# A retention and scan pipeline: the masked state update held in PSUM, three state slots, another order of steps

## The diff under test

`kvmask` is dropped: the masked outer products are written into PSUM bank 2. `retain` gets three slots, indexed by the running number of the tile. Both updates of a chunk follow the masking directly; the first scores of a chunk, which write banks 1 and 2, wait for the second update. The lists of steps of all engines are laid out anew; those of TensorE and parts of those of VectorE and GpSimd are shown, those of ScalarE and of the DMAs are left out. ScalarE's list begins at another point of the cycle and has one step more.

```diff
--- before.py
+++ after.py
@@ -163,7 +163,7 @@
         hid_scale = sb("hid_scale", [P, HT])
         wide_ints = sb("wide_ints", [P, 4])
         wide_flag = sb("wide_flag", [P, 1], I32)
-        retain = sb("retain", [P, TT, FT, P])
+        retain = sb("retain", [P, 3, FT, P])
         hstate = sb("hstate", [P, NS, FT])
...
@@ -229,7 +229,6 @@
         kdec = sb("kdec", [P, TT, D])
         vpad = sb("vpad", [P, TT, HEADS // 2, 3 * DH])
         vtok = vpad[:].rearrange("p t j (s e) -> p t j s e", s=3)[:, :, :, 0:3:2, :]
-        kvmask = sb("kvmask", [P, TT, FT, P])
         probs = sb("probs", [P, 4, 512])
         squares = probs[:, 1, :]
         hid = sb("hid", [P, HT, T])
@@ -406,7 +405,7 @@
 
             if f == 0 and pair == 0:
                 pe.wait_ge(g_gated, c + 1)
-                pe.wait_ge(k_decayed, TT * c + 2)
+                pe.wait_ge(state_ready, TT * (c + 1))
             else:
                 pe.wait_ge(probs_made, 8 * c + 4 * f + 2 * pair)
             for t in range(TT):
@@ -429,7 +428,7 @@
                         pe.wait_ge(cleared, 1)
                 tok = slice(t * P, (t + 1) * P)
                 for g in range(FT):
-                    last = nc.tensor.matmul(banks[0][:, g * T + t * P:g * T + (t + 1) * P], retain[:, t, g, :],
+                    last = nc.tensor.matmul(banks[0][:, g * T + t * P:g * T + (t + 1) * P], retain[:, (TT * c + t) % 3, g, :],
                                             qTd[:, g, tok], start=t == 0 and g == 0, stop=False,
                                             skip_group_check=True)
             last.then_inc(states_read, 1)
...
@@ -823,22 +822,21 @@
         def dve_outer(dve, c):
             mask = const("headmask").unsqueeze(1).to_broadcast([P, TT * FT, P])
             dve.wait_ge(outer_made, c + 1)
-            nc.vector.tensor_tensor(kvmask[:].rearrange("p t f e -> p (t f) e"),
+            dve.wait_ge(k_decayed, TT * (c + 1))
+            nc.vector.tensor_tensor(banks[2][:].rearrange("p (g e) -> p g e", e=P),
                                     banks[0][:].rearrange("p (g e) -> p g e", e=P), mask,
                                     ALU.mult).then_inc(outer_masked, 1)
 
         @per_chunk
         def dve_carry(dve, c, t):
-
+            g = TT * c + t
             dve.wait_ge(outer_masked, c + 1)
-            if t == TT - 1:
-                dve.wait_ge(states_read, c + 1)
-                dve.wait_ge(state_ready, TT * c + t)
-            else:
-                after(dve, state_ready, TT * c)
+            after(dve, states_read, c)
+            after(dve, state_ready, g)
             for f in range(FT):
-                last = nc.vector.scalar_tensor_tensor(retain[:, (t + 1) % TT, f, :], retain[:, t, f, :],
-                                                      const("chunkdecay")[:, f:f + 1], kvmask[:, t, f, :],
+                o = (t * FT + f) * P
+                last = nc.vector.scalar_tensor_tensor(retain[:, (g + 1) % 3, f, :], retain[:, g % 3, f, :],
+                                                      const("chunkdecay")[:, f:f + 1], banks[2][:, o:o + P],
                                                       ALU.mult, ALU.add)
             last.then_inc(state_ready, 1)
 
...
             pe_keys_values(pe, i, 0)
             pe_gate_up(pe, i - 1, f1, 4, True)
+            pe_down(pe, i - 1, f1, 1)
+            pe_norm_turn(pe, i - 3, n5)
             pe_keys_values(pe, i, 1)
-            pe_down(pe, i - 1, f1, 1)
             pe_gate_up(pe, i - 1, f1, 5, True)
+            pe_gate_up(pe, i - 3, f3, 0, low)
             pe_down(pe, i - 1, f1, 2)
-            pe_scan_skip(pe, i - 2)
-            pe_gate_up(pe, i - 3, f3, 0, low)
+            pe_gate_up(pe, i - 3, f3, 1, low)
             pe_down(pe, i - 1, f1, 3)
-            pe_gate_up(pe, i - 3, f3, 1, low)
             pe_down(pe, i - 1, f1, 4)
             pe_down(pe, i - 1, f1, 5)
+            pe_outer(pe, i)
+            pe_scan_skip(pe, i - 2)
+            pe_gate_up(pe, i - 3, f3, 2, low)
+            pe_collect(pe, i - 2, 0)
             pe_gates(pe, i)
-            pe_collect(pe, i - 2, 0)
-            pe_gate_up(pe, i - 3, f3, 2, low)
-            pe_outer(pe, i)
             pe_gate_up(pe, i - 3, f3, 3, low)
             pe_collect(pe, i - 2, 1)
-            pe_scores(pe, i, 0, 0)
             pe_gate_up(pe, i - 3, f3, 4, low)
             pe_norm_turn(pe, i - 1, n3)
+            pe_scores(pe, i, 0, 0)
             pe_states(pe, i)
             pe_gate_up(pe, i - 3, f3, 5, low)
             pe_scores(pe, i, 0, 1)
...
             pe_down(pe, i - 3, f3, 0)
-            pe_collect(pe, i - 2, 2)
             pe_gate_up(pe, i - 1, f2, 0, low)
-            pe_gate_up(pe, i - 1, f2, 1, low)
             pe_down(pe, i - 3, f3, 1)
             pe_down(pe, i - 3, f3, 2)
+            pe_collect(pe, i - 2, 2)
+            pe_down(pe, i - 3, f3, 3)
+            pe_gate_up(pe, i - 1, f2, 1, low)
             pe_values(pe, i, 0)
             pe_scores(pe, i, 1, 0)
             pe_gate_up(pe, i - 1, f2, 2, low)
-            pe_down(pe, i - 3, f3, 3)
+            pe_collect(pe, i - 2, 3)
+            pe_gate_up(pe, i - 1, f2, 3, low)
             pe_scores(pe, i, 1, 1)
-            pe_gate_up(pe, i - 1, f2, 3, low)
-            pe_collect(pe, i - 2, 3)
             pe_down(pe, i - 3, f3, 4)
+            pe_gate_up(pe, i - 1, f2, 4, low)
             pe_down(pe, i - 3, f3, 5)
-            pe_gate_up(pe, i - 1, f2, 4, low)
             pe_values(pe, i, 1)
             pe_gate_up(pe, i - 1, f2, 5, low)
+            pe_down(pe, i - 1, f2, 0)
             pe_group_var(pe, i)
             pe_collect(pe, i - 2, 4)
-            pe_down(pe, i - 1, f2, 0)
             pe_down(pe, i - 1, f2, 1)
             pe_down(pe, i - 1, f2, 2)
             pe_down(pe, i - 1, f2, 3)
...
             dve_up(dve, i - 5, f3, 1)
-            dve_scan(dve, i - 4, 5)
-            dve_gates(dve, i - 2)
             dve_outer(dve, i - 2)
+            dve_carry(dve, i - 2, 0)
+            dve_carry(dve, i - 2, 1)
             dve_gate(dve, i - 5, f3, 2)
             dve_up(dve, i - 5, f3, 2)
-            dve_carry(dve, i - 2, 0)
+            dve_scan(dve, i - 4, 5)
             dve_gate(dve, i - 5, f3, 3)
+            dve_gates(dve, i - 2)
+            dve_up(dve, i - 5, f3, 3)
+            if i == 3:
...
+            dve_norm_stats(dve, i - 3, n4)
             if i == 2:
                 dve_weights(dve, 6)
-            dve_norm_stats(dve, i - 3, n4)
             dve_project(dve, i - 2)
             dve_norm_stats(dve, i - 2, n2)
             dve_scan(dve, i - 4, 14)
...
             dve_scan(dve, i - 4, 15)
...
+            dve_state_inputs(dve, i - 3)
             dve_norm_stats(dve, i, n1)
-            dve_state_inputs(dve, i - 3)
-            if i == 2:
-                dve_wide(dve, 1)
-            dve_carry(dve, i - 2, 1)
-            dve_steps_size(dve, i - 3)
             dve_gate(dve, i - 2, f1, 0)
             dve_up(dve, i - 2, f1, 0)
-            dve_scan_back(dve, i - 4)
-            dve_norm_stats(dve, i - 4, n5)
...
+            dve_gate(dve, i - 2, f1, 1)
+            dve_steps_size(dve, i - 3)
+            dve_scan_back(dve, i - 4)
...
         def pool_step(pool, i):
+            pool_collect(pool, i - 3, 2)
+            if i == 2:
+                pool_wide_spread(pool)
+            pool_drive(pool, i - 3, 4)
+            pool_collect(pool, i - 3, 3)
             pool_drive(pool, i - 3, 5)
             pool_collect(pool, i - 3, 4)
-            if i == 2:
-                pool_wide_spread(pool)
             pool_drive(pool, i - 3, 6)
+            pool_norm_stats(pool, i, n1)
+            pool_drive(pool, i - 3, 7)
             pool_collect(pool, i - 3, 5)
-            pool_drive(pool, i - 3, 7)
-            pool_collect(pool, i - 3, 6)
-            pool_norm_stats(pool, i, n1)
             pool_norm_stats(pool, i - 2, n4)
             pool_norm_stats(pool, i - 1, n2)
+            pool_collect(pool, i - 3, 6)
             pool_norm_split(pool, i - 2, n4)
             pool_norm_split(pool, i - 1, n2)
```

More of the change, by code:

```diff
@@ L1114, in act_first @@
             act_weights(act, 1)
+            act_tables(act)
             act_weights(act, 2)
-            act_tables(act)
             act_weights(act, 3)
@@ L1120, in act_step @@
         def act_step(act, i):
+            act_keys_values(act, i - 1, 1)
+            act_gate_up(act, i - 4, f3, 1)
+            act_decay(act, i - 3, 4)
+            act_gate_up(act, i - 4, f3, 2)
+            act_decay(act, i - 3, 5)
+            if i == 2:
+                act_weights(act, 8)
+            act_norm_apply(act, i - 2, n3)
+            if i == 1:
+                act_weights(act, 6)
+            act_gates(act, i - 1)
+            act_gate_up(act, i - 4, f3, 3)
+            act_decay(act, i - 3, 6)
+            act_norm_turn(act, i - 2, n3)
+            act_gate_up(act, i - 4, f3, 4)
+            act_decay(act, i - 3, 7)
+            act_gate_up(act, i - 4, f3, 5)
```

(149 more changed lines are left out.)

1 line of the change is left out of this document (removed).

## The program it belongs to

```python
x = x + _L0_attn_a_ref(_layernorm(x), ...)   # retention, 16 heads of 16
x = x + _L0_ffn_ref(_layernorm(x), ...)      # integer weights with scales
x = x + _L0_attn_b_ref(_layernorm(x), ...)   # selective scan, 16 states per feature
x = x + _L0_ffn_ref(_layernorm(x), ...)
# the part of the retention that the change acts on:
scores = jnp.einsum('bhsd,bhtd->bhst', q, k) * Dm[None]   # Dm: gamma ** (s - t), causal
ret = jnp.einsum('bhst,bhtd->bhsd', scores, v)
```

## The kernel as it stood

| | before |
|---|---|
| median of 3 runs | 704.22 us (704.14 to 708.88) |
| profiled execution, own time | 706.26 us |
| span of its records | 703.8 us |
| PE busy | 584.3 us (83%) |
| PEld busy | 525.3 us (75%) |
| DVE busy | 533.6 us (76%) |
| POOL busy | 411.1 us (58%) |
| ACT busy | 378.2 us (54%) |
| mean granted TensorE clock | 0.922 |

### Its profile

How to read it: one execution, slowest core, us unless ns; L and a number is a source line. 1 busy time by engine, 2 the same in 40 slices (tenths; PEclk the granted TensorE clock), 3 DMA queues, 4 the chain that set the end, 5 groups by cost and what they waited for, 6 DMA issues and landing times.

```text
span 703.8 us, 11941 instructions
## 1 busy us (share of the span) xinstructions
PE 584.3 (83%) x4384; PEld 525.3 (75%) x4384; DVE 533.6 (76%) x1065; ACT 378.2 (54%) x747; POOL 411.1 (58%) x358
## 2 busy tenths in 40 slices
PE   0474799796989997999799989998999888945637
PEld 0453789696969986998699879987998786944526
DVE  3664665389869996999699969996899679856733
ACT  3422524564567546864776468546854665445411
POOL 0300201366767776777677767776777569848940
PEclk9975799797999999999999999999999999986958
DMA  8600000041003211421132112211320132212300
GB/s 315 216 1 0 1 1 1 13 128 72 31 5 116 65 58 34 107 76 53 40 97 86 44 48 93 90 32 45 94 89 32 47 93 89 76 55 97 83 22 15
DMA packets 26923, 46.83 MB, mean 67 GB/s; under 512 B 2800, under 2 KB 9456, under 8 KB 26736
## 3 DMA queue, kind: packets, MB, share of 16 engines
q1 hardware_dynamic: 26864, 46.05, 20.3%
HBM read 43.68 MB, written 2.36 MB: 65 GB/s over the span
## 4 chain that ended last, share of the span: by engine, by line
PE 61%; DVE 13%; ACT 8%; POOL 8%; issue 5%; DMA 3%; SPq 2%; POOLq 0%; DVEq 0%; ACTq 0%
PE bank L302 30%; PE bank L354 14%; PE bank L506 5%; PE bank L417 4%; POOL hbuf L990 3%; PE bank L444 3%; POOL hbuf L978 3%; DVE n_stats L716 2%; DVE hbuf L922 2%; PE bank L320 2%; DMA dn_int<-w_dn_dram 2%; ACT gated L744 2%; SPq L1003 2%; ACT bank L646 1%; POOL n_rstd L951 1%
## 5 line engine op out<-in xcount | busy, mean ns | idle before, releaser
L922 DVE TENSOR_TENSOR_SCAN hbuf<-bank,hstate,hbuf 128x256 f32<-128x256 f32 x256 | 177.5, 734 | 42.2 <-ACT bank L646 41.0
L978 POOL TENSOR_TENSOR hbuf<-du,b_rep 128x1024 f32<-128x1024 f32 x64 | 151.8, 2378 | 46.1 <-PE bank L506 40.5
L646 ACT ACTIVATE bank<-delta,a_neg 128x256 f32<-128x256 f32 x256 | 111.6, 469 | 87.8 <-DVE hbuf L922 87.8
L990 POOL TENSOR_TENSOR hbuf<-hbuf,c_rep 128x1024 f32<-128x1024 f32 x64 | 152.1, 2377 | 5.2
L302 PE MATMUL bank<-in_f_hi,gu_hi 128*128 128x256 f32 x384 | 108.5, 310 | 6.4 <-DVE hid L774 4.8
L951 POOL TENSOR_TENSOR n_rstd<-n_var,cst 128x2 f32<-128x2 f32 (+1 forms) x40 | 31.1, 778 | 129.5 <-DVE n_var L721 91.2
L302 PE MATMUL bank<-in_f_lo,gu_hi 128*128 128x256 f32 x384 | 98.7, 285 | 0.0
L354 PE MATMUL bank<-dn_int,hid 128*128 128x256 f32 x384 | 89.6, 381 | 0.7 <-issue 0.7
L506 PE MATMUL bank<-cst,hbuf 128*128 128x128 f32 x512 | 75.5, 297 | 10.9 <-POOL hbuf L990 10.9
L564 ACT ACTIVATE hid<-bank,gate_half 128x256 f32<-128x256 f32 x96 | 45.2, 471 | 73.1 <-PE bank L302 71.3
L302 PEld LDWEIGHTS bank<-in_f_hi,gu_hi 128*128 128x128 f32 x384 | 74.2, 193 | 13.7 <-DVE hid L774 7.2
(11 more groups left out here) (155 smaller groups left out, 1305.8 us busy)
## 6 DMA issues: line engine op xcount, KB each, us to landing
c_rep<-bc_dram SPq DMA_DIRECT2D x64, 256.0 KB, 3.6
b_rep<-bc_dram SPq DMA_DIRECT2D x64, 256.0 KB, 3.4
xr<-x_dram SPq DMA_DIRECT2D x8, 256.0 KB, 5.8
out_dram<-xr SPq DMA_DIRECT2D x8, 256.0 KB, 2.2
raw_w<-w_dram SPq DMA_DIRECT2D x2, 768.0 KB, 11.9
raw_gu<-w_gu_dram SPq DMA_DIRECT2D x2, 768.0 KB, 12.8
raw_qkvg<-w_qkvg_dram SPq DMA_DIRECT2D x2, 512.0 KB, 7.7
cst<-consts_dram SPq DMA_DIRECT2D x1, 1024.0 KB, 10.1
```

What stands on the lines that cost most here:

```text
L646: nc.scalar.activation(banks[6][:, ft * T:(ft + 1) * T], delta[:, c % 2, ft, :], ACT.Exp, scale=a_neg[:, k:k + 1]).then_inc(decay_made, 1)
L922: nc.vector.tensor_tensor_scan(h, banks[6][:, ft * T:(ft + 1) * T], h, hstate[:, n, ft:ft + 1], ALU.mult, ALU.add).then_inc(scanned, 1)
L978: nc.gpsimd.tensor_tensor(hbuf[:, g % 3], du[:].unsqueeze(1).to_broadcast([P, 2, FT, T]), b_rep[:, g % RING].unsqueeze(2).to_broadcast([P, ...
L990: nc.gpsimd.tensor_tensor(h, h, c_rep[:, g % RING].unsqueeze(2).to_broadcast([P, 2, FT, T]), ALU.mult).then_inc(outs_made, 1)
```

## Expected

The prediction took TensorE to bound the steady steps, with a serial stretch of 10.65 us in each. It summed 8 x (0.2 + 0.3) + 4 = 8 us of gain, so 704.2 - 8 = 696 us, range 680 to 714 us.

## Timing with the edit

New time over old: 1.0079, so slower.

The changed kernel takes 711.28 us (median of 12 runs, 705.49 to 714.14), the kernel before 705.6 us beside it (median of 12 runs). The ratio is 1.0079, with a 95% interval of 1.0053 to 1.0105: slower by 0.8%. Ten of the other executions had a granted clock of 0.915 to 0.922 and took 709.7 to 714.1 us; the eleventh, at 0.936, took 705.5 us.

What follows compares the result with a forecast made beforehand.

Steps and rivals of the forecast that it cites:

- TensorE bounds the steps, with a serial stretch between them: Steady step of 71.06 us: TensorE works nearly without a gap for 60 us, apart from a serial 10.65 us.
- The updates are freed of their stretching, up to 23 us of VectorE, almost none of it on the path: State updates on VectorE: reading products from PSUM saves up to 2.87 us a step, with 0.2 us on the path.
- The serial stretch stays within half a microsecond, and 0.2 + 0.3 us a step are gained: Residual to next norm's turn: 10.65 us stays within half a microsecond; the sum counts 8 x (0.2 + 0.3) us.
- 4 us shrink at the start and the end: Waits of the first steps and of the end, where the layout decides: may shrink by an estimated 4 us.
- The way to slower: Outer products wait for decayed keys, first scores for mask and updates: 3.46 us a step, 732 us; slower over 1%: 0.20.

## Looking back

### Why the prediction was wrong

It forecast 696 us, 8 us less than before; measured are 711.28 us against 705.6 us, 0.79% slower (0.53 to 1.05%).

The main cause: the work that the change takes away, 20 us of VectorE, did not lie on the path that sets the end, and the new lists of steps make TensorE wait longer at other places. There are two of them.

- **The start.** Up to the third projection's sum TensorE is idle for 61.33 us instead of 57.48 us, 3.85 us more. With the keys' low part put back ahead of the queries' on VectorE, which takes back one of these waits, the idle time was 59.10 us.
- **The steady steps.** The group norm's chain ends behind TensorE's last feed-forward product and holds up the residual and the output projection, and with them the whole step: 71.45 us instead of 71.06 us. With one link of that chain cut from 0.69 to 0.29 us the step fell to 71.05 us. From the third to the eighth projection's sum the traces take 357.21 us instead of 355.75 us, 1.46 us more.

From the eighth projection's sum to the end the traces need nearly the same time (147.2 us before, 146.8 us after). The three parts sum to 3.85 + 1.46 - 0.34 = 5.0 us; that this is the loss of a typical execution, 5.7 us, is an estimate, as the profiled one was not typical: its clock of 0.940 took 2.49 us off TensorE's busy time ahead of the third projection, and its span is only 2.5 us above that of before. Two other traces, whose kernels differ from the changed one by the shortened link and by a wait filled with idle products, had a mean clock of 0.921 and 0.920 and times of 711.33 and 712.07 us, near the median. In them the third projection's sum began at 207.6 and 206.4 us, not at 202.2 us.

- **"TensorE bounds the steps, with a serial stretch between them": held.** The runs give a step of about 71.05 us, plus the time by which the group norm's last link ends behind TensorE's last product, plus TensorE's wait for the scores' banks or the state. Ends 0.39, 0.71 and 1.68 us behind go with steps of 71.45, 71.78 and 72.74 us, and a wait of 0.42 or 1.53 us alone with 71.57 or 72.63 us, all within 0.1 us. The residual's own delay is 0.13 us too small for this: beyond the 0.04 us of before it grew by 0.27, 0.59 and 1.56 us. The rest comes behind it, where the output projection also waits for that last link and its sum begins 1.93 us behind the residual instead of 1.80 us.
- **"The updates are freed of their stretching, up to 23 us of VectorE, almost none of it on the path": held.** The sum fell from 31.06 to 11.01 us, and the time did not fall. The Trainium skill ("SBUF — State Buffer", section "Who interferes with whom") says that a VectorE instruction with two inputs in SBUF contends with a GpSimd instruction that reads SBUF. The traces agree: beside a GpSimd product of 2.40 us four updates took 3.35 us with the product in SBUF, and no update above 0.349 us with it in PSUM.
- **"The serial stretch stays within half a microsecond, and 0.2 + 0.3 us a step are gained": the gain failed.** The stretch from the residual to the turn of the next norm kept its length (10.79 us instead of 10.65 us), but nothing was gained; the step grew by 0.39 us. The sum had no loss in it from the group norm's chain, whose last link ended 0.22 us ahead of TensorE's last product before (in the steps from 341 us on; in the one before these it ended 0.12 us behind) and ends 0.39 us behind it after. The slack was in the timeline of before, a VectorE gap of 0.26 us ahead of the residual, and was not read.
- **"4 us shrink at the start and the end": this step failed, with the wrong sign.** It was a guess. The end gained 0.3 us, and the start lost: TensorE's idle time up to the third projection grew by 3.85 us. One wait of it is known by its cause. VectorE's list now has the queries' low part ahead of the keys', and TensorE waits 3.90 us instead of 1.74 us for it in chunk 0. With the keys first again that wait was 1.78 us, chunk 0's projection came 1.3 us earlier, and the kernel took 708.3 us.
- **The way to slower, "up to 3.46 us a step at the first scores": the wait exists, but the size and the place were off.** With the products in PSUM and the order of before, the scores waited 0.42 us in the steady step and 12.0 us in all, and the kernel took 711.29 us. The new order hides that wait, and needs PSUM for it: with the new order and the products in SBUF the kernel took 723.96 us.

What stays open is the rest of the start, 1.6 us of idle time with the keys put back, and no kernel had both the keys put back and the link shortened, so that the two together bring the time of before back is not shown. The granted clock does not explain the loss: up to the third projection it was 0.89 in the changed kernel and 0.86 before, and where it falls differs. Between the first and the second projection the changed kernel needs 64.1 us instead of 58.8 us, at a clock of 0.86 instead of 0.91; between the second and the third it needs 68.9 us instead of 73.9 us, at 0.95 instead of 0.86. In the first of these stretches the clock falls to 1.2 GHz at 103.7 us, behind a wait of 1.58 us that ended at 102.96 us; the old order showed no fall there. The Trainium skill ("TensorE: Matmul & The Clock Gate", section "What's actually happening") says that the clock goes by how busy TensorE has recently been; the trace agrees, since the fall went away when that wait was filled with idle products, and the stretch took 61.5 us. But the kernel still took 710.82 us, and in its trace the next stretch took 71.9 us instead of 68.9 us.

### What to carry to other kernels

Ask of every time saved whether it lies on the chain of waits; 20 us of VectorE lay beside it here. When lists of steps are laid out anew, look up the joins between chains (here the residual and the output projection, which need the last product and the group norm) and how much slack each had: 0.22 us of slack turned into 0.39 us of delay shows in every steady step. In-order lists carry a delay on: two of the edits that were to bring the chain forward made it later, one by a scan that had to wait 2.86 us ahead of the chain's scaling, the other by a decay that waited 0.83 us for a scan ahead of the chain's root, so read who stands ahead of the link on its own engine before you move it. And compare the starts of two kernels by idle time and granted clock together, in more than one trace: here a stretch that got over 5 us longer was followed by one that got 5.0 us shorter.

### What the hardware showed beyond that

A wait of 1.58 us of TensorE, ended at 102.96 us, was followed by 10.2 us at the lower granted clock, from 103.7 us on (a mean of 0.74 from 96 to 116 us, against 1.00 with that wait filled); a second wait of 0.53 us came behind the fall. And the executions of the changed kernel scatter more, 705.5 to 714.1 us against 703.3 to 708.9 us before; its two fastest are those with the highest granted clock (0.936 and 0.940).
